# Banded attention entwined with both feed-forward parts, its scores issued ahead of its values, two of its layer norms applied by GpSimd

### Which function is being tuned?

```python
x = L0_attn_a_q                                               # 8 x 512 x 128, float32
x = x + _L0_attn_a_ref(_layernorm(x), k, v, scale_factor, dropout_p)
x = x + _L0_ffn_ref(_layernorm(x), ew, act_w, We, be, Wq, Wk, Wv, Wo, ln_g, ln_b)
x = x + _L0_attn_b_ref(_layernorm(x), Wq, Wk, Wv, Wo, slopes) # the banded attention
x = x + _L0_ffn_ref(_layernorm(x), ew, act_w, We, be, Wq, Wk, Wv, Wo, ln_g, ln_b)

def _L0_attn_b_ref(x, Wq, Wk, Wv, Wo, slopes):                # 16 heads of 8
    q, k, v = (einsum('bsd,od->bso', x, W).reshape(B, S, H, dk) for W in (Wq, Wk, Wv))
    scores = einsum('bqhd,bkhd->bhqk', q, k) / sqrt(dk) + slopes * rel
    scores = where(abs(rel) <= 16, scores, -inf)
    out = einsum('bhqk,bkhd->bqhd', softmax(scores), v).reshape(B, S, D)
    return einsum('bsd,od->bso', out, Wo)

def _L0_ffn_ref(inputs, ...):
    nodes = {-1: inputs}
    for c in range(6):                                        # full attention, 8 heads of 16
        q, k, v = (ew[c, j] * (nodes[src[j]] @ We[e[j]] + be[e[j]]) for j in range(3))
        nodes[c] = act_w[c] * _mha(q, k, v, Wq[c], Wk[c], Wv[c], Wo[c]) + q
    return _layernorm(nodes[5], ln_g, ln_b)
```

### What does the change do?

The banded stage is cut into pieces (first, second, head, middle, tail) that each engine runs after the steps of the feed-forward pipelines: tile 0 after the last five steps of the first part, tile 7 and the end after the first two steps of the second part, tiles 1 to 6 between them. The loads of the banded stage are issued two units before the end of the first part. Arrays are moved in SBUF, and the first two tiles get other PSUM banks, so that the stage does not overlap what a feed-forward part still uses. TensorE issues the second half of the scores ahead of the values of the tile before, the next tile's first half of the scores ahead of its own values, and the output projection ahead of the next query projection. The layer norm of the banded attention's input and that of the second part's input are applied by GpSimd from SBUF, in four instructions each. VectorE instead of GpSimd builds the edge biases and fills the rows of ones of the key stacks, one stack after each of three early steps. The diff, cut to its core, in the order SyncE, GpSimd, TensorE, VectorE after the shared functions:

```diff
+        y_banks = [bank[0], bank[4]] + [misc] * (B - 2)
+        xt_banks = [bank[1], bank[6]] + [misc] * (B - 2)
+        q_banks = [bank[2], bank[5]] + [bank[6]] * (B - 2)
+        k_banks = [bank[0], bank[6]] + [misc] * (B - 2)
+        v_banks = [bank[6], bank[5]] + [bank[6]] * (B - 2)
+        v_rests = [bank[5], bank[6]] + [misc] * (B - 2)
...
+        def banded_around(pieces):
+            first, second, head, middle, tail = pieces
+            def after_first(v):
+                if v == UNITS - 1 and first:
+                    first()
+                if v == UNITS and second:
+                    second()
+                if v == UNITS + 1:
+                    head(0)
+                if v == UNITS + 2:
+                    middle(0)
+                if v == UNITS + 3:
+                    tail(0)
+            def in_between():
+                for b in range(1, B - 1):
+                    head(b)
+                    middle(b)
+                    tail(b)
+                head(B - 1)
+            def after_second(v):
+                if v == -2:
+                    middle(B - 1)
+                    tail(B - 1)
+                    head(B)
+                if v == -1:
+                    middle(B)
+                    tail(B)
+                    head(B + 1)
+            return after_first, in_between, after_second
...
+                    if f and isinstance(u, int) and u <= FIRST:
+                        sp.wait_ge(y_full, B)
+                        sp.wait_ge(node_st, 16 * (B + (u + 1 if u < FIRST else B)))
...
+                    if f and isinstance(u, int) and u < RING:
+                        sp.wait_ge(w_full, 2 * B)
+                        if u:
+                            sp.wait_ge(wo_full, 2 * B)
+                            sp.wait_ge(w_turned, 4 * B)
...
+            def first_loads(v):
+                if v != UNITS - 2:
+                    return
+                sp.wait_ge(v_full, UNITS)
+                sp.wait_ge(kh_full, UNITS)
+                sp.wait_ge(k_split, UNITS)
+                load_node(0)
...
+            ffn(0, first_loads)
+            for b in range(B - 2):
+                stores(b)
...
-                def first(v):
-                    if v == -AHEAD:
-                        pool.wait_ge(k_split, UNITS * f + 1)
-                        for i in range(RING):
-                            nc.gpsimd.memset(stack_k[i][ROWS:ROWS + PARTS, :, :], 1.0).then_inc(stack_ones, 1)
-                            pool.wait_ge(stack_ones, RING * f + i + 1)
...
+            def normalised(src, dst, kind, b, place, signal):
+                pool.wait_ge(ln_rstd, norm_count(kind, b) + 1)
+                for c in range(C):
+                    last = nc.gpsimd.tensor_scalar(dst[:, c, :], src[:, c, :], mv[:, place, c, 0:1], rstd[:, place, c:c + 1],
+                                                   ALU.subtract, ALU.mult)
+                last.then_inc(signal, 1)
+            def input_normalised(b):
+                root("x", b, 1e-5, 0)
+                at_least(pool, xt_full, 2 * B + b)
+                normalised(xb[b % 4], xn, "x", b, 0, bx_done)
+            def first_gain(v):
+                if v != UNITS:
+                    return
+                root("y", 0, 1e-6, 1)
+                for pad in kpad + [xtp]:
+                    nc.gpsimd.memset(pad[:, 0:WIN], 0.0)
+                    nc.gpsimd.memset(pad[:, WIN + S:2 * WIN + S], 0.0).then_inc(b_zero, 1)
+                gain(0)
+                input_normalised(0)
+            def second():
+                pool.wait_ge(b_masks, 3)
+                spread_queries(0, 0)
+                spread_queries(0, 1)
+            def head(b):
                 if live_b(b):
                     spread_values(b)
+                if b == 0:
+                    root("y", 1, 1e-6, 1)
                 if live_b(b + 1):
                     gain(b + 1)
-                    root("x", b + 1, 1e-5, 0)
+                    input_normalised(b + 1)
+            def middle(b):
+                if live_b(b + 1):
                     spread_queries(b + 1, 0)
                     spread_queries(b + 1, 1)
                 if live_b(b - 1):
                     root("o", b - 1, 1e-5, 2)
+                    at_least(pool, xo_full, b - 1)
+                    normalised(xb[(b - 1) % 4], xn_out, "o", b - 1, 2, bo_done)
+            def tail(b):
                 if live_b(b + 2):
                     root("y", b + 2, 1e-6, 1)
-            pool_count[0] = own2 + 3 * B
-            over = lambda t: t[:, :].unsqueeze(1).to_broadcast([P, C, D])
+            after_first, in_between, after_second = banded_around((None, second, head, middle, tail))
+            def after_second_(v):
+                after_second(v)
+                if v == -1:
+                    pool.wait_ge(xo_out, B)
+                    pool.wait_ge(node_st, 16 * 2 * B)
+                    nc.gpsimd.memset(rcp_rows[:, :, :], 0.0).then_inc(rcp_zero, 1)
+            ffn_run(0, after_first, first_gain)
+            in_between()
...
+            def turn_inputs(b):
+                pe.wait_ge(y_out, b + 1)
+                pe.wait_ge(bx_done, b + 1)
+                to_width(xn, xt_banks[b]).then_inc(xt_full, 1)
+            def first():
+                pe.wait_ge(s_free, C * H * UNITS)
+                node_to_tokens(0)
+            def second():
+                turn_inputs(0)
+                pe.wait_ge(wb_in, 32)
+                project(0)
+            def head(b):
+                if b == 0:
+                    pe.wait_ge(exp_done, C * H * UNITS)
+                    pe.wait_ge(b_zero, 3)
+                    windowed_scores(0, 0)
+                    pe.wait_ge(o_low_out, UNITS)
+                    pe.wait_ge(o_high_out, UNITS)
+                    project_values(0)
+                    node_to_tokens(1)
                 if live_b(b):
-                    windowed_scores(b, 0)
+                    windowed_scores(b, 1)
                 if live_b(b - 1):
                     windowed_values(b - 1, 1)
                 if live_b(b - 2):
...
                     at_least(pe, bv_out, min(b + 1, B))
                     at_least(pe, xo_out, b - 2)
                     to_width(xn_out, side_bank).then_inc(xo_full, 1)
-                if live_b(b):
-                    windowed_scores(b, 1)
+            def middle(b):
                 if live_b(b - 1):
                     outputs_to_width(b - 1)
                 if live_b(b + 1):
-                    pe.wait_ge(y_out, b + 2)
-                    pe.wait_ge(bx_done, b + 2)
-                    to_width(xn, misc).then_inc(xt_full, 1)
-                    project(b + 1)
+                    turn_inputs(b + 1)
                 if live_b(b - 1):
                     project_outputs(b - 1)
                 if live_b(b + 1):
+                    project(b + 1)
                     project_values(b + 1)
+            def tail(b):
+                if b == 0:
+                    pe.wait_ge(nd_out, UNITS)
                 if live_b(b + 2):
                     node_to_tokens(b + 2)
+                if live_b(b) and live_b(b + 1):
+                    windowed_scores(b + 1, 0)
+                if b == 0:
+                    pe.wait_ge(b_masks, 5)
                 if live_b(b):
                     windowed_values(b, 0)
...
+                    i = {-AHEAD: 0, 0: 1, 1: 2}.get(v)
+                    if i is not None:
+                        dve.wait_ge(k_split, UNITS * f + 1)
+                        if f:
+                            dve.wait_ge(w_full, 2 * B)
+                        else:
+                            dve.wait_ge(x_st, 16 * B)
+                            dve.wait_ge(xt_out, 2 * B)
+                            dve.wait_ge(node_st, 16 * B)
+                        if f and i:
+                            dve.wait_ge(wo_full, 2 * B)
+                        nc.vector.memset(stack_k[i][ROWS:ROWS + PARTS, :, :], 1.0).then_inc(stack_ones, 1)
+                run(dve, step, after)
...
+            def first():
+                node_measured(0)
...
+                gained(0)
...
+                input_measured(0)
+            def head(b):
+                if b == 0:
+                    dve.wait_ge(b_edges, 4)
+                    dve.wait_ge(pv_done, BURSTS)
                 if live_b(b):
                     scaled(b, 0)
-                if live_b(b + 1):
-                    at_least(dve, x_done, b + 1)
-                    normalise(y, xy, norm_count("y", b + 1), 1).then_inc(y_out, 1)
+                if live_b(b + 1) and b:
+                    gained(b + 1)
                 if live_b(b):
                     maxima(b, 0)
+                if b == 0:
+                    for v_ in vbd:
+                        nc.vector.tensor_copy(v_[:, :, QUAD * DB:VB],
+                                              head_parts.unsqueeze(1).to_broadcast([P, (BLOCKS + 1) * QUAD, QUAD])).then_inc(b_masks, 1)
+                    node_measured(1)
```

(121 more changed lines are left out.)

137 lines of the change are left out of this document (64 added, 73 removed).

### What did one profiled run look like?

One profiled execution on the slowest core, in us unless ns is written; L12 is line 12 of the kernel. 1 busy time (PEld: TensorE's weight loads), 2 busy tenths in 40 slices (PEclk: granted clock), 3 DMA queues, 4 the chain that ended last, 5 costly groups with the idle time before them and its releaser, 6 DMA issues.

```text
span 3267.0 us, 71002 instructions
## 1 busy us (share of the span) xinstructions
PE 2917.2 (89%) x20799; PEld 1440.6 (44%) x20799; DVE 2409.2 (74%) x4455; ACT 2090.1 (64%) x4155; POOL 1510.3 (46%) x1660
## 2 busy tenths in 40 slices
PE   6759999999999999995545489999999999999993
PEld 5534444444444444442334334444444444444431
DVE  4548888888888888881566478888888888888852
ACT  2317777777777777773455337777777777777770
POOL 2154555554444455532443254554444455555515
PEclk9969999999999999997566579999999999999996
DMA  3144555555555555541000154555555555555522
GB/s 101 46 110 112 127 126 126 123 126 123 125 121 123 122 123 126 127 94 44 12 28 25 34 136 116 128 126 121 126 121 121 122 123 123 127 126 124 124 70 69
DMA packets 257429, 344.98 MB, mean 106 GB/s; under 512 B 63642, under 2 KB 208558, under 8 KB 238894
## 3 DMA queue, kind: packets, MB, share of 16 engines
q1 hardware_dynamic: 257326, 343.62, 44.0%
HBM read 220.25 MB, written 87.30 MB: 94 GB/s over the span
## 4 chain that ended last, share of the span: by engine, by line
PE 82%; issue 6%; POOL 5%; DVE 3%; DMA 2%; ACT 1%; SPq 1%; POOLq 0%; ACTq 0%; DVEq 0%
PE bank L957 22%; PE bank L976 21%; PE bank L983 21%; PE bank L899 3%; PE bank L933 3%; PE bank L919 3%; PE bank L930 2%; PE bank L908 2%; PE bank L1020 1%; ACT pt L1159 1%; PE bank L1033 1%; POOL rstd L606 1%; DVE negm L1342 1%; POOL arena L698 1%; PE bank L1009 1%
## 5 line engine op out<-in xcount | busy, mean ns | idle before, releaser
L1342 DVE TENSOR_REDUCE negm<-bank 128x1 f32<-128x512 f32 x3072 | 1907.6, 684 | 439.3 <-PE bank L976 437.7
L1159 ACT ACTIVATE pt<-bank 128x512 f32<-128x512 f32 x3072 | 1667.0, 595 | 620.0 <-PE bank L983 579.3
L976 PE MATMUL bank<-arena 96*128 96x512 bf16 x3072 | 1179.5, 385 | 12.5 <-DMA arena<-parts_between 5.6
L983 PE MATMUL bank<-arena 99*128 99x512 bf16 x3072 | 1168.1, 381 | 11.0 <-ACT pt L1159 7.0
L957 PE MATMUL bank<-pt,va 128*32 128x512 f32 x6144 | 766.7, 603 | 0.0
L673 POOL TENSOR_TENSOR qparts<-qh,unit 128x512 bf16<-128x512 f32 x96 | 99.8, 1039 | 953.1 <-ACT qh L1168 953.0
L983 PEld LDWEIGHTS bank<-arena 99*128 99x128 bf16 x3072 | 297.1, 97 | 501.5 <-ACT pt L1159 381.7
L976 PEld LDWEIGHTS bank<-arena 96*128 96x128 bf16 x3072 | 300.0, 98 | 448.4 <-issue 305.6
L957 PEld LDWEIGHTS bank<-pt,va 128*32 128x32 f32 x6144 | 158.0, 109 | 290.8 <-issue 290.0
L686 POOL TENSOR_TENSOR o_low<-o_low,rcp_rows 128x512 f32<-128x512 f32 x96 | 123.0, 1281 | 132.7 <-DMA rcp_rows<-reciprocals_between 132.7
L899 PE MATMUL bank<-nodes,wqk 128*128 (+2 forms) x576 | 142.3, 332 | 41.2 <-DMA wqk<-projections 41.2
(11 more groups left out here) (162 smaller groups left out, 2770.1 us busy)
## 6 DMA issues: line engine op xcount, KB each, us to landing
arena<-parts_between SPq DMA_DIRECT2D x192, 384.0 KB, 5.5
arena<-parts_between SPq DMA_DIRECT2D x192, 256.0 KB, 5.7
parts_between<-qparts SPq DMA_DIRECT2D x96, 384.0 KB, 8.2
parts_between<-kparts SPq DMA_DIRECT2D x96, 384.0 KB, 2.5
xv<-nodes SPq DMA_DIRECT2D x102, 256.0 KB, 2.3
arena<-parts_between SPq DMA_DIRECT2D x192, 128.0 KB, 6.6
rcp_rows<-reciprocals_between SPq DMA_DIRECT2D x768, 32.0 KB, 1.8
wqk<-projections SPq DMA_DIRECT2D x96, 129.0 KB, 2.1
```

The lines of the kernel that those rows point to most:

```text
L976: mm(s_ring[((r * H + h) * C + c) % S_BANKS][:, :], stack_q[r][0:ROWS, h, c * P:(c + 1) * P], stack_k[r][0:ROWS, h, :], start=True, stop=T ...
L983: mm(t_ring[c % T_BANKS][:, :], stack_k[tr_][0:ROWS + PARTS, th, c * P:(c + 1) * P], stack_q[tr_][0:ROWS + PARTS, th, :], start=True, stop ...
L1159: nc.scalar.activation(pt[:, keep(c, tr_, th), :], t_ring[c % T_BANKS][:, :], ACT.Exp, scale=float(DH) ** -0.5).then_inc(exp_done, 1)
L1342: nc.vector.tensor_reduce(out=negm[:, r, c, h:h + 1], in_=s_ring[((r * H + h) * C + c) % S_BANKS][:, :], op=ALU.max, axis=AX.X, negate=Tru ...
```

### What were the times without the change?

| what | us |
|---|---|
| time, median of 3 runs | 3257.53 (3254.02 to 3258.35) |
| the profiled execution, its own time | 3268.78 |
| its span in the trace | 3267.0 |
| busy: TensorE / VectorE / ScalarE / GpSimd | 2917.2 / 2409.2 / 2090.1 / 1510.3 |
| mean granted TensorE clock | 0.929 of full speed |

### Did it help?

Run time went down by 2.5%.

| what | before | changed |
|---|---|---|
| time, median of 4 runs, us | 3256.16 | 3174.60 |
| ratio, 95% interval | | 0.9752 (0.9735 to 0.9769) |
| profiled execution, its own time / span, us | 3268.78 / 3267.0 | 3174.11 / 3172.3 |
| busy: TensorE / VectorE / ScalarE / GpSimd, us | 2917.2 / 2409.2 / 2090.1 / 1510.3 | 2903.2 / 2417.1 / 2090.6 / 1538.9 |

The kernel is 81.6 us faster. The predicted time was 3142 us, the range 3105 to 3185 us. The profiled execution of before took 12.6 us more than the median of its kernel, so the two traces differ by 94.7 us; where trace and median disagree, the median counts.

What follows compares the result with a forecast made beforehand. Latency was taken to bound both ends of the banded stage, a TensorE-VectorE loop its inside. Front 55, inside 30, back 25 and ones 5 us sum to 115 us less: 3142 us, between 3105 and 3185 us.

Steps and rivals of the forecast that it cites:

- the tiles: Inside the banded stage: scores issued ahead of values and outputs ahead of queries shorten six tiles by 5 us each, 30 us.
- the 14.8 us a tile: Inside, VectorE per tile: 7.6 us wait for scores, 4.5 us for projected output, 2.7 us of norms; a third counted.
- the two layer norms on GpSimd: Inside the banded tiles: two norms of four 0.34 us instructions leave VectorE, 2.7 us, but join GpSimd's chain from statistics to queries.
- the front: End of first feed-forward part: tile 0 runs within the last exponentials and reciprocals, tile 1's scores near 1545 us, 55 us less.
- GpSimd's share of the drain: End of first feed-forward part: GpSimd still has to normalise the last two units in between; no separate size given.
- The back: Start of second feed-forward part: first two units' preparation runs under the last two tiles, most of 38.5 us goes; 25 us counted.
- The ones: Rows of ones of the key stacks, written by VectorE instead of GpSimd: some 5 us more gained.
- The strongest way to slower: Eight small GpSimd norm instructions at 1.89 us each add 15 us a tile, some 120 us: 3265 us; slower 0.04.

### Why the prediction came out as it did

The forecast was 115 us less: 55 us from the overlap of the banded stage with the end of the first feed-forward part, 30 us from shorter banded tiles, 25 us from the overlap with the start of the second part, and 5 us from writing the ones on VectorE. 81.6 us were measured. The sign and the range held; of the four terms of the sum one had the wrong sign, two were too large and one too small. That the range held was in part luck: the tiles brought 44.6 us, and with only the 30 us counted for them the time would have been about 3189 us, outside the range that ended at 3185 us.

The main cause of the gain is the order of TensorE inside the banded tiles. Before, VectorE waited for scores that stood behind the values in TensorE's order, and the values waited for VectorE. Scores ahead of values break that loop: VectorE's wait for scores fell from 7.6 to 2.3 us a tile, and a tile from 36.0 to 28.9 us. With the old order put back alone, the kernel took 3206.5 us, 31.9 us more than the changed one, and VectorE waited 8.6 us a tile again. The prediction counted a third of the 14.8 us a tile that it saw, 30 us in all; order and norms together are worth 44.6 us, since the kernel with both put back took 3219.2 us. The overlap in front, at 30.7 us, comes close to the order alone.

The prediction expected the two layer norms on GpSimd to relieve VectorE, at a price in GpSimd's chain. With the new order that price ate the relief: put back on VectorE in the changed kernel they made no difference that can be measured (3172.3 against 3174.6 us). On GpSimd one norm instruction takes 0.80 us where VectorE takes 0.34 us, and GpSimd takes 73 of the 173 us of six tiles in the changed kernel's chain of waits, and none with the norms on VectorE. With the old order as well put back, where VectorE and TensorE wait for each other, the norms on VectorE cost 12.7 us more.

The Trainium skill, on the page Perfetto Trace Analysis, section Optimizing Scalar/DVE Operations, warns that moving work between these two engines might not help, because they share a read port of SBUF. The runs agree with the new order, where the move brought nothing, and not with the old one, where it was worth 12.7 us; that the port plays a part no run here shows.

The step that failed most is the front. The prediction had the scores of tile 1, the second banded tile, near 1545 us, 55 us earlier; they came at 1568.6 us, and with the whole front overlap taken away the kernel took 3205.3 us, so it is worth 30.7 us. In TensorE's order tile 1 waits for the last node of the first part, and the pieces of tile 0 slow just this drain, since on each engine they are issued between the drain's own instructions: the last node came 82.1 us after the last row maximum, against 62.0 us without the overlap. On TensorE alone, tile 0's work stood for 11 us between two pieces of one node's projection that without it follow within 1 us. Eight loads for the stage also sat ahead of a unit's sums in SyncE's queue, and the last unit took 5.8 us longer. Drain and last unit, 25.9 us together, account for the 24 us between 55 and 31. The prediction had named GpSimd's share of the drain and priced neither TensorE's nor the queue.

The back was forecast at 25 us and is worth 15.3 us (3189.9 us without it). The forecast took most of 38.5 us from the second part's first weights to its scores, but that was a misreading: the chain of waits does not show the first eight scores, which ran 28.3 us after the weights. The overlap hides that stretch and delays the end of the banded stage: from tile 7's first scaling to the stage's last layer norm 50.3 us pass with it and 36.9 us without it.

The ones had the wrong sign. They were to give 5 us. That much is there when they leave GpSimd's block at the start of a part: spread over GpSimd's steps, the two parts start 4.3 and 5.4 us faster than before. On VectorE two fills of 3.5 us in each part stand in front of row maxima for which TensorE waits, and the starts became 5.8 and 4.5 us slower than before. With the ones on GpSimd, one stack per step, the kernel took 3150.9 us, 23.7 us less than the changed kernel.

The parts add up to about the whole: 30.7 in front, 44.6 inside and 15.3 at the back, less the 10.3 us that the starts lost against before, give 80.3 us of the 81.6 measured. The closeness is partly chance: each of the three gains is uncertain by some 5 to 7 us, and by the ratios to before on each chip the same sum gives 76 us. The strongest way to slower, GpSimd taking 1.89 us for each norm instruction, did not come: it took 0.80 us. (Its time was given as 3265 us; 3142 and 120 us make 3262.)

The Trainium skill's Perfetto Trace Analysis, section Optimization Strategy, says that where the most contended engine changes over time, interleaving the regimes may help. The runs agree, with 30.7 and 15.3 us for the two seams; about as much again, 44.6 us, came from inside one regime.

### What carries over to other kernels?

Where two engines wait for each other in turn, look at the order of the instructions first: issue what the other engine needs next ahead of what needs the other engine. Then look again where the longest chain lies, for it moves: here it went from TensorE to GpSimd, and work moved from VectorE to GpSimd no longer paid. When a stage is laid under the drain of another, its pieces delay the drain on every engine and in every queue where they are issued ahead of it; if the stage later waits for the end of that drain, take the delay off the gain. In a chain of waits the first row of a kind need not be the first of its kind that ran; read the engine's own timeline too. A fill that is off the path on an idle engine should stay there: spread it over steps rather than move it to the engine whose results the bottleneck awaits.

### What did the runs show of the hardware?

The two clock levels of TensorE showed inside the banded tiles: 64 score matmuls of one shape took 3.69 us where the granted clock was 0.50 of full speed, 1.2 GHz (1539.98 us), and 2.01 us where it was 1.00, 2.4 GHz (1568.56 us):

```profile
1539.98 3.69 PE L1112 MATMUL bank<-nodes,arena 32*128 32x64 f32 x64
...
1568.56 2.01 PE L1112 MATMUL bank<-nodes,arena 32*128 32x64 f32 x64
```

Over six tiles the mean granted clock was 0.63 before, 0.64 with the old order put back, and 0.69 in the changed kernel. So some of what the order brings may be a faster clock, but the clock is not the main part of it: with order and norms both put back it was 0.68, and a tile still took 34.4 us.
